# Cross-attention's output projection, summed over eight chunks, in another order among TensorE's last steps

**Profiler page.** The page is one execution under the profiler, slowest core; times in us unless marked ns, Lnnn a source line. Parts: engine busy times, 40 slices in busy tenths (PEclk is TensorE's granted clock), DMA queues, the critical chain, the costliest instruction groups (busy, mean ns, idle before and its releaser), DMA issues.

```text
span 607.9 us, 12035 instructions
## 1 busy us (share of the span) xinstructions
PE 550.5 (91%) x4198; PEld 334.1 (55%) x4211; DVE 342.6 (56%) x1566; ACT 367.8 (61%) x879; POOL 113.1 (19%) x208
## 2 busy tenths in 40 slices
PE   8897898989998888987998888999997999999998
PEld 3543444444545444454544443776674677767776
DVE  5867777836663548537677766666455252414112
ACT  2868777846982468725788776455645765435331
POOL 3169000002661146511520000000001000000000
PEclk9999899999999978899899999999999999999999
DMA  7700000000000000007100000000000000000000
GB/s 214 234 1 3 1 3 1 2 1 2 2 1 1 1 1 1 2 1 241 38 2 2 2 1 3 0 2 2 1 1 1 0 1 2 2 0 18 1 0 18
DMA packets 9595, 12.26 MB, mean 20 GB/s; under 512 B 2360, under 2 KB 7104, under 8 KB 9280
## 3 DMA queue, kind: packets, MB, share of 16 engines
q1 hardware_dynamic: 9536, 11.50, 6.3%
HBM read 10.97 MB, written 0.52 MB: 19 GB/s over the span
## 4 chain that ended last, share of the span: by engine, by line
PE 69%; ACT 14%; DVE 10%; issue 6%; POOL 1%; DVEq 0%; ACTq 0%
PE bank L704 14%; PE bank L721 14%; PE bank L464 6%; ACT pT L1139 4%; PE bank L426 3%; PE bank L401 3%; PE bank L629 3%; PE bank L668 2%; ACT pT L1069 2%; PE bank L437 2%; PE bank L591 2%; PE bank L345 2%; PE bank L607 1%; PE bank L293 1%; PE bank L921 1%
## 5 line engine op out<-in xcount | busy, mean ns | idle before, releaser
L1664 DVE CUSTOM_DVE_ANT_0 rest<-bank,con 128x128 bf16<-128x128 f32 (+3 forms) x256 | 112.9, 487 | 42.3 <-PE bank L426 41.5
L1069 ACT ACTIVATE pT<-bank 128x512 f32<-128x512 f32 (+1 forms) x192 | 91.5, 535 | 17.8 <-PE bank L444 17.6
L1856 DVE SCALAR_TENSOR_TENSOR x<-bank,gate,x 128x128 f32<-128x128 f32 x128 | 36.2, 344 | 95.0 <-PE bank L721 94.5
L1191 ACT ACTIVATE wide<-bank,cols 128x512 f32<-128x512 f32 x64 | 42.8, 688 | 39.2 <-PE bank L704 39.2
L1139 ACT ACTIVATE pT<-pT,xneg 128x154 f32<-128x154 f32 x128 | 53.0, 416 | 19.3 <-DVE xneg L1737 15.2
L721 PEld LDWEIGHTS bank<-values_x,wide 128*128 128x128 f32 x512 | 59.4, 192 | 6.2 <-issue 6.2
L721 PE MATMUL bank<-values_x,wide 128*128 128x128 f32 x512 | 59.6, 275 | 0.0
L426 PE MATMUL bank<-qkT 64*128 64x128 bf16 (+3 forms) x256 | 54.3, 308 | 5.6 <-DVE top L1664 1.9
L1438 POOL TENSOR_TENSOR ln_r<-ln_var,ln_pow 128x4 f32<-128x4 f32 x12 | 12.2, 1014 | 247.7 <-DVE ln_var L1486 247.7
L704 PE MATMUL bank<-zT,early 128*128 128x512 f32 x128 | 57.8, 594 | 0.0
L1058 ACT COPY qkT<-bank 128x1024 bf16<-128x1024 bf16 x32 | 32.6, 1018 | 29.2 <-PE bank L401 28.0
(11 more groups left out here) (274 smaller groups left out, 933.3 us busy)
## 6 DMA issues: line engine op xcount, KB each, us to landing
early<-in_we SPq DMA_DIRECT2D x1, 2048.0 KB, 7.8
w_l<-in_w SPq DMA_DIRECT2D x1, 1024.0 KB, 6.7
x<-in_x SPq DMA_DIRECT2D x2, 256.0 KB, 3.7
early<-in_xWk SPq DMA_DIRECT2D x1, 512.0 KB, 6.5
early<-in_xWv SPq DMA_DIRECT2D x1, 512.0 KB, 7.5
early<-in_xWq SPq DMA_DIRECT2D x1, 512.0 KB, 7.8
early<-in_xWo SPq DMA_DIRECT2D x1, 512.0 KB, 7.0
con<-in_con SPq DMA_DIRECT2D x1, 384.0 KB, 3.3
```

The costliest lines, as they stand in the source:

```text
L1069: af(pT[:, g % 3, hh, at:at + w], bank[4 + m % 3][:, 0:w], ACT.Exp)\
L1191: ins = af(hT[:, m % 8, :], bank[2 + m % 4][:], ACT.Silu, bias=be1[:, f:f + 1])
L1664: v.tensor_tensor_reduce(s_scr[:, i % 2, 0:w], bank[1 + n_item % 3][:, 0:w], causal[:, TOK - w:TOK], 1.0, LOWEST, ALU.add, ALU.max, top[:, ...
L1856: ins = v.scalar_tensor_tensor(dst, o[:, t * P:t * P + P], gate[:, b, t, e:e + 1], dst, ALU.mult, ALU.add)
```

**Old kernel.**

- median of 3 runs: 608.06 us (605.79 to 608.78)
- the profiled execution's own time: 609.68 us
- its span: 607.9 us
- TensorE matmuls busy (PE): 550.5 us, 91% of the span
- TensorE weight loads (PEld, overlap PE): 334.1 us, 55%
- VectorE (DVE): 342.6 us, 56%
- ScalarE (ACT): 367.8 us, 61%
- GpSimd (POOL): 113.1 us, 19%
- the chain of work that ended last: PE 69%, ACT 14%, DVE 10%, issue 6%

**Task.**

```python
def _L0_xattn_ref(q, k, v, mask, Wq, Wk, Wv, Wo, bo):   # B=2, 512 tokens, 154 context rows
    h, d = (16, 64)
    qh, kh, vh = heads_split(q @ Wq), heads_split(k @ Wk), heads_split(v @ Wv)
    dots = jnp.einsum('bhid,bhjd->bhij', qh, kh) * d ** (-0.5)
    dots = jnp.where(mask[:, None, :, :], mask_value, dots)
    attn = jax.nn.softmax(dots, axis=-1)
    out = jnp.einsum('bhij,bhjd->bhid', attn, vh)
    out = out.transpose(0, 2, 1, 3).reshape(b, n, h * d)
    return out @ Wo + bo          # 1024 -> 128: eight chunks of 128

x = x + _L0_attn_ref(_layernorm(x, axis=-1), ...)
x = x + _L0_xattn_ref(_layernorm(x, axis=-1), ctx_1024, ctx_1024, mask_BxSxS2_bk1, ...)
x = x + _L0_ffn_ref(_layernorm(x, axis=-1), ...)
```

**Modification.** The projection becomes a function that adds one chunk to all four tiles, and is called for chunk 0 after the last transposes, for chunks 1 and 2 after the last turn of the remainder, for chunks 3 to 5 after the remainder's values, and for chunks 6 and 7 behind them. Its sum is kept in `bank[3]` in place of `bank[7]`; the next attention's raw scores wait for x before they write that bank. The filler matmuls of step n + 5 (4) and of the end (3) are gone.

```diff
@@ -419,6 +419,8 @@
                         g, i = divmod(n_item, 8)
                         t = i // 2
                         pe.wait_ge(S("qk_turned"), g + 1)
+                        if s == 2 and n_item == 2:
+                            pe.wait_ge(x_added, 4)
                         for hh in range(2):
                             if n_item + hh >= 3:
                                 pe.wait_ge(S("max_done"), n_item + hh - 2)
@@ -638,6 +640,18 @@
                         mm(xo_bank[e][:], vr[r, b, pair, :], xrT[r, g % 2, :], start=False, stop=True,
                            skip_group_check=True).then_inc(S("o_full"), 1)
 
+                def project_out(c):
+
+                    if c == 0:
+                        loaded(pe, "wo_x")
+                        pe.wait_ge(S("max_done"), XC * NT * (b + 1))
+                    pe.wait_ge(S("oT_ready"), XC * b + c + 1)
+                    for t in range(NT):
+                        last = mm(bank[3][:, t * P:t * P + P], oxT[:, c, t * P:t * P + P], wo_x[:, c, :],
+                                  start=(c == 0 and t == 0), stop=(c == XC - 1), skip_group_check=True)
+                    if c == XC - 1:
+                        last.then_inc(S("proj_full"), 1)
+
                 n = XC * NT
                 for i in range(n + 8):
                     if i < n:
@@ -648,8 +662,6 @@
                         project_qkv(2, 0)
                     if i == 8 or i in (1, 2, 3) and b == 0:
                         keep_busy(4 if i == 8 else 2, bank[7])
-                    if i == n + 5:
-                        keep_busy(4, bank[0])
                     if i >= 5 and i % 2 and i < n + 5:
                         transposes((i - 5) // 2)
                     pair, r = divmod(i - 12, 8)
@@ -660,15 +672,13 @@
                             values(pair, r - 1)
                         if r == 3:
                             rest_values(pair)
-                loaded(pe, "wo_x")
-                keep_busy(3, bank[0])
-                pe.wait_ge(S("oT_ready"), XC * (b + 1))
-                for t in range(NT):
-                    for c in range(XC):
-                        last = mm(bank[7][:, t * P:t * P + P], oxT[:, c, t * P:t * P + P], wo_x[:, c, :],
-                                  start=(c == 0), stop=(c == XC - 1))
-                last.then_inc(S("proj_full"), 1)
-
+                    if i == n + 3:
+                        project_out(0)
+                    if i == n + 4:
+                        project_out(1)
+                        project_out(2)
+                for c in range(3, XC):
+                    project_out(c)
 
             def router_input(b):
                 S = lambda name: sem(f"m6_{name}")
@@ -1781,7 +1791,7 @@
                 loaded(dve, "rows")
                 link(v.tensor_tensor(xb, xb, bo.unsqueeze(1).to_broadcast([P, NT, P]), ALU.add))
                 dve.wait_ge(S("proj_full"), b + 1)
-                v.tensor_tensor(xb, xb, bank[7][:].rearrange("p (t c) -> p t c", t=NT), ALU.add)\
+                v.tensor_tensor(xb, xb, bank[3][:].rearrange("p (t c) -> p t c", t=NT), ALU.add)\
                     .then_inc(x_added, 1)
                 dve.wait_ge(x_added, 2 + b + 1)
 
```

**Effect.** The kernel now needs 1.1% less time.

The changed kernel took 601.40 us, median of 4 executions (600.23 to 602.74), against 608.42 us for the kernel before on the same chip (4 executions, 605.79 to 611.45): a ratio of 0.9889, 95% interval 0.985 to 0.9928. Forecast were 603.7 us, 601.6 to 606.8.

A forecast was written before the change was run, and what follows sets the result against it. TensorE was taken to set each cross-attention batch's end, its stretch falling from 13.2 to 11.1 us, 2.1 to 2.3 us per batch. So 608.06 - 2 x 2.2 gave 603.7 us, range 601.6 to 606.8 us.

The forecast's parts named there:

- The three early chunks are no gift.: Batch end, TensorE: three chunks ahead of the values push them from 188.47 to about 190.3 us, last copies nearly 2 us later.
- The next three chunks cover the copies: TensorE after the remainder's values: three more chunks, 2.8 us, cover VectorE's last output copies entirely, leaving TensorE no wait.
- The sum of 11.1 us for the turn, the values and the projection: TensorE, each batch's end: 0.65 + 1.94 + 1.13 + 7.41 = 11.1 us in place of 13.2 us, perhaps 0.1 us less.
- Both gains reach the end: After both batches: next queries, then next attention's normalization, wait for the sum, so 2.1 to 2.3 us per batch reaches the end.
- The new wait of the next attention's raw scores: Ahead of the scores' third bank: costs little, since VectorE must take its sum before the first maximum anyway.
- the clock as a risk on one side only: Fillers gone, TensorE's clock could fall from 0.87 to 0.77 over 27 us per batch: 5.8 us, ending at 609.5; slower 0.06.

**Why the prediction was right in its mechanism, and what its sum and range left out.**

The main cause of the outcome: VectorE's copies of the last two outputs no longer stand between TensorE and the projection. Six of eight chunks don't need those copies and now stand ahead of the two that do, and TensorE is still on them when the copies end, so it has no wait left from the last transposes of a batch to the next work; that stretch fell from 13.33 to 10.98 us in each batch, 4.7 us in all, and in 12 executions of the changed kernel and 17 of the kernel before the medians differ by 4.62 us.

- *What the parts are worth.* With the seven filler matmuls alone taken out the stretch was 12.79 us. With the chunks moved under the copies as well, none of them earlier, it was 11.29 us; with three moved further ahead of the values, 10.98 us. So of 2.35 us per batch 0.54 are the fillers, 1.50 the covered copies, 0.31 the early chunks, taken in this order. The second step also changed the order of the sum and its bank, but its 64 records took 7.41 us against 7.38 us, so that is not where the 1.50 us come from. With the early chunks kept and the others held until the copies were done, a wait of 1.38 us came back.
- *"The three early chunks are no gift."* Right: they delay the values and the copies. In the kernel before, the remainder's values (L638) began 3.58 us after the last transposes, and the copies stood right behind them; now they begin 5.35 us after (185.81 to 191.16 us), 1.77 us later where nearly 2 us were forecast. The next three chunks cover the copies all the same, and with room: the prediction put six chunks ahead of the copies' end (193.61 us), but only four and a half are done by then (12 of the last 40 records, at 0.114 us each). The early chunks do earn something, 0.31 us: without them the values follow the start of the last turn by 0.84 us (187.53 to 188.37 us, with a wait of 0.19 us in it), and with them the next chunk follows it by 0.43 us (186.98 to 187.41 us).
- *The sum of 11.1 us for the turn, the values and the projection.* Slightly too large: from the turn's old place, right behind the transposes, to the projection's end TensorE took 192.22 + 4.73 - 186.09 = 10.86 us. It added whole durations, and back to back each matmul group begins before the one ahead of it has ended; 0.1 us had been allowed for that. The gain per batch was 2.35 us, where 2.1 to 2.3 us were forecast; the 4.4 us forecast for both batches stand against 4.62 us between the medians.
- *Both gains reach the end.* Right: between the end of the first batch and the second the two profiles agree within 0.01 us outside the stretches at different clock, and behind the second batch the two profiles run 332.16 and 331.99 us to their ends. The new wait of the next attention's raw scores, for the sum to leave its bank, cost nothing: these scores follow the attention's first turn by 2.43 us in both kernels (278.17 - 275.74 and 268.94 - 266.51).
- *The step that failed: the clock as a risk on one side only.* The prediction let the clock only cost time (609.5 us) and had no term by which it could give some; the low end of its range, 601.6 us, lay 2.1 us under its forecast, and the first measured median was 601.4 us. The clock moves either way by itself. Of the 7.0 us in the first comparison, 4.7 are the change; the other 2.3 us were not there with more executions, where both kernels had the same mean clock (0.9834 and 0.9831) and the difference was 4.62 us. So these 2.3 us came from which executions were met: chance, and not the change. The feared fall of the clock, by another tenth over 27 us in each batch, isn't in the profiles: over the 27 us of the second batch that it named, the clock was 0.87 before, and 0.94 and 0.87 in two profiled executions of the changed kernel. Whether the fillers hold the clock up a little isn't settled: with them put back into the changed kernel the mean clock was 0.987 in ten executions, and in the changed kernel 0.9875 in four and 0.983 in twelve.

On the clock, the Trainium skill, "TensorE: Matmul & The Clock Gate", section "What's actually happening", says that it has two levels, 1.2 and 2.4 GHz, of which the lower is the default. The traces agree with the two levels: the 128x384 matmul record of one program takes 486 ns in a stretch granted in full and 847 ns in one granted half.

**What to carry to other kernels.**

Where a long sum ends a stage and only its last terms are late, run the early terms in the engine's wait for the late ones. It is the wait that pays, and no more than the wait: with six chunks of 0.91 us each ahead of the late two, the 1.47 us wait went and 1.5 us per batch were earned, and moving three of the six still further ahead on the same engine earned only 0.3 us more. By these rows two chunks would have covered it; that is an estimate, and no run tried it. When a wait is filled with real work, take the fillers out of it: the same seven cost 0.54 us where most of them lay in waits and 1.41 us where there was none. And before a difference of one per cent is explained, compare it with what the unchanged kernel spreads over, at equal granted clock.

**What the runs showed of the hardware that was not expected.**

One unchanged program moved by 8.9 us with its granted clock: of the 31 executions of the kernel before that stood beside four of the experiments, those at a mean clock of 0.994 took 602.73 to 602.87 us and those at 0.978 610.24 to 611.58 us. That is about twice what the change is worth. In the stretches told of here the clock is 1.00 or 0.50, and those at half come at different places and in different lengths: 240 to 246 us in the kernel before and about 235.5 to 238.5 us in the kernel after, in the same work of batch 1. Another, from 457 to 460 us, is in the kernel after only: the same work, from 465.55 to 469.2 us in the kernel before, ran in full (four matmul records of L752 in 0.60 us, against 1.06 us). With the same idle time of 1.22 to 1.23 us ahead of the next attention's projections, two executions of the changed kernel had them once at full clock and once mostly at half. What decides which of them it is, the runs don't show.
